# A decoder layer whose experts are run in two groups of streams, with PSUM banks handed out from one pool

### What is the reference?

```python
x = _layernorm(x + attn(x))                  # SELF, 16 query heads of 8, 4 key heads
x = _layernorm(x + xattn(x, ctx))            # CONTEXT makes its keys, CROSS attends
h = _rmsnorm(x, ln1_w)                       # ROPE: rotary attention
x = x + rope_attention(h) @ wo.T
h = _rmsnorm(x, ln2_w)
topw, topi = jax.lax.top_k(softmax(h @ gate_w.T), 2)     # topw divided by its sum
for e in range(8):
    g = jax.nn.silu(h @ w1[e].T) * (h @ w3[e].T)         # 128 -> 256
    out = out + (g @ w2[e].T) * wfull[:, e:e + 1]
x = _layernorm(x_in + x + out)
```

### What was edited?

The order of steps is another: the three attention blocks of streams 0 and 1 come earlier, and CROSS and ROPE of streams 2 and 3 later. The experts are run twice, once for streams 0 and 1 (`upA`, `downA`) and once for streams 2 and 3 (`upB`, `downB`), and all their stages stand in the same lists as those of attention; `upA.0` stands ahead of the last stages of step 13 (CROSS of stream 3), and `upB.0` behind those of step 15. The two products of a unit and group now lie in one bank (256 columns each). The first group takes SiLU as (1 + tanh(x/2)) x with two VectorE operations, its factor of a half being put into the routing weights; the second group takes SiLU and one operation. The eight banks have no fixed roles: a table gives each product its bank, and one count for each bank says how often it was read. Some small tiles are doubled. The last normalization of streams 0 and 1 and their store come before the second group's end. 35 warm matmuls stand in place of 27.

```diff
-EARLY_SPLIT = 3
-EARLY_ROUTED = 2
-EARLY_UP = 2
 FUSED = 2
-LAST_UNITS = 2
+GROUP = 2
+GROUPS = STREAMS // GROUP
+FIRST, SECOND = range(GROUPS)
+EXPERTS = 8
...
-ORDER = ((SELF, 0), (SELF, 1), (CONTEXT, 0), (SELF, 2), (CONTEXT, 1), (SELF, 3),
-         (CONTEXT, 2), (CROSS, 0), (CONTEXT, 3), (CROSS, 1), (CROSS, 2), (CROSS, 3),
-         (ROPE, 0), (ROPE, 1), (ROPE, 2), (ROPE, 3))
...
+ORDER = ((SELF, 0), (SELF, 1), (SELF, 2), (CONTEXT, 0), (CROSS, 0), (CONTEXT, 1), (CROSS, 1), (SELF, 3),
+         (ROPE, 0), (CONTEXT, 2), (ROPE, 1), (CROSS, 2), (CONTEXT, 3), (CROSS, 3), (ROPE, 2), (ROPE, 3))
...
+        "B1a.6 C3.4 B1a.7 A1.8 B1b.6 A2.8 B1b.7 B2.6 warm.17 A2.9 C1.6 warm.21 warm.7 warm.19 C2.6 A3.8 warm.1 C3.6 B2.7 A1.10 "
+        "A1.11 A3k.8 A2.10 A4a.8 A4b.8 C1.7 A3.9 A3.10 A2.11 A2.12 warm.12 C2.7 A5.8 warm.24 A3k.10 C3.7 warm.10 B1a.8 B1b.8 "
+        "A4a.10 A1.13 A3.11 A4b.10 A3.12 A4a.11 A4b.11 B2.8 warm.0 A5.10 C1.8 A2.13 B1a.10 A5.11 B1b.10 A3.13 warm.2 C2.8 "
+        "B1a.11 B1b.11 A4a.13 A4b.13 B2.10 B2.11 C1.10 C3.8 C1.11 C2.10 A5.13 C3.10 C2.11 E1.8 C3.11 B1a.13 E1.10 A1.14 B1b.13 "
+        "upA.0 upA.1 upA.2 B2.13 router.0 C1.13 A2.14 downA.0 C2.13 upA.3 C3.13 warm.13 upA.4 A3.14 A1.15 upA.5 A3k.14 A2.15 "
+        "downA.1 A4a.14 A4b.14 upA.6 A3.15 upA.7 warm.9 A3k.15 warm.25 upA.8 A4a.15 A5.14 A4b.15 downA.2 B1a.14 B1b.14 A5.15 "
+        "upA.9 B1a.15 B1b.15 downA.3 B2.14 upA.10 upA.11 C1.14 B2.15 downA.4 C2.14 C1.15 upA.12 C3.14 C2.15 upA.13 C3.15 upA.14 "
+        "upA.15 E1.14 downA.5 E1.15 warm.23 downA.6 router.1 upB.0 upB.1 upB.2 upB.3 upB.4 upB.5 downB.0 upB.6 downB.1 upB.7 "
...
+        "upB.8 upB.9 upB.10 downB.2 downB.3 upB.11 downA.7 upB.12 upB.13 downB.4 upB.14 downB.5 upB.15 downB.6 downB.7 warm.28",
...
+BANKS = ("0111223334 5556701234 5670145623 7104235160 3514260351 4762033551 4276553104 2227641072 5364572413 "
...
-    return stream_of(n) % 2
+    if kind_of(n) == CONTEXT:
+        return stream_of(n) % 2
+    return sum(kind_of(m) != CONTEXT for m in range(n)) % 2
...
+def times_read(table):
+
+    count, held = {}, {}
+    for output, bank in table.items():
+        count[output] = held.get(bank, 0)
+        held[bank] = count[output] + (output[0] != "warm")
+    return count
...
+        def is_read(*output):
+
+            return bank_read[table[output]], read_before[output] + 1
...
+            def take(*output):
+
+                if read_before[output]:
+                    pe.wait_ge(read_sem(*output), read_before[output])
+                return bank(*output)
...
+            def router(g):
+
+                pe.wait_ge(gate_done, 2)
+                for j in streams_of[g]:
+                    pe.wait_ge(*is_read("E1", step_of(ROPE, j)))
+                out_ = take("router", g)
+                for i, j in enumerate(streams_of[g]):
+                    o = out_[:, E * i:E * i + E]
+                    mm(o, hT_hi[:, cols(j)], gate_r[:, 0, :], start=True, stop=False)
+                    mm(o, hT_hi[:, cols(j)], gate_r[:, 1, :], start=False, stop=False)
+                    t = mm(o, hT_lo[:, cols(j)], gate_r[:, 0, :], start=False, stop=True)
+                t.then_inc(logits, 1)
+
+            def up(g, u):
 
                 e, f = u // FC, u % FC
-                if f == 0:
-                    pe.wait_ge(w13_split, e + 1)
+                tokens = tokens_of[g]
+                pe.wait_ge(w13_split, e + 1)
+                if u == 0:
+                    for j in streams_of[g]:
+                        pe.wait_ge(*is_read("E1", step_of(ROPE, j)))
+                both = take(("upA", "upB")[g], u)
                 for w in range(2):
-                    o = up_banks(u)[w][:, tokens]
-                    if u >= 3:
-                        pe.wait_ge(g_done, u - 1)
+                    o = both[:, H * w:H * w + H]
                     c = (2 * e + w) * F + f * P
                     mm(o, w13_hi[:, c:c + P], hT_hi[:, tokens], start=True, stop=False)
                     mm(o, w13_lo[:, c:c + P], hT_hi[:, tokens], start=False, stop=False)
-                    if u == 0 and tokens.stop == N:
-                        pe.wait_ge(hT_low, STREAMS)
                     t = mm(o, w13_hi[:, c:c + P], hT_lo[:, tokens], start=False, stop=True)
-                    if tokens.stop == N:
-                        t.then_inc(up_done, 1)
-
-            def up_piece(i):
-
-                u, tokens, outs = piece(i)
-                e, f = u // FC, u % FC
-                pe.wait_ge(w13_split, e + 1)
-                pe.wait_ge(g_done, n_units - LAST_UNITS - 1 + i // 2)
-                for w in range(2):
-                    c = (2 * e + w) * F + f * P
-                    mm(outs[w], w13_hi[:, c:c + P], hT_hi[:, tokens], start=True, stop=False)
-                    mm(outs[w], w13_lo[:, c:c + P], hT_hi[:, tokens], start=False, stop=False)
-                    mm(outs[w], w13_hi[:, c:c + P], hT_lo[:, tokens], start=False, stop=True).then_inc(up_done, 1)
-
-            def E1(n):
-
-
-                if kind_of(n) == ROPE:
-                    j = stream_of(n)
-                    if n == STEPS - 1:
-                        pe.wait_ge(gate_done, 2)
-                        pe.wait_ge(res, level(res, n))
-                        for i in range(EARLY_ROUTED):
-                            router(i)
-                    pe.wait_ge(h_done, level(h_done, n))
-                    pe.wait_ge(k_evac, level(k_evac, STEPS - 1))
-                    if j:
-                        pe.wait_ge(hT_low, level(hT_low, n - 1))
-                    nc.tensor.transpose(bQ[:, cols(j)], H2[:, j, :], ident[:, :]).then_inc(hT_done, 1)
-
-            def ahead(n):
-
-                u = n - (STEPS - EARLY_UP)
-                if u >= 0:
-                    pe.wait_ge(hT_low, EARLY_ROUTED)
-                    pe.wait_ge(s_max, level(s_max, STEPS - 1))
-                    pe.wait_ge(exp_done, level(exp_done, STEPS - 1))
-                    up(u, first_tokens)
+                t.then_inc(up_done[g], 1)
+
+            def up_a(u):
+                up(FIRST, u)
+
+            def up_b(u):
+                up(SECOND, u)
+
+            def down(g, e, j, out):
+
+                for f in range(FC):
+                    t = mm(out, G[(FC * e + f) % 4][:, cols(j)], w2_f[:, (e * FC + f) * P:(e * FC + f + 1) * P],
+                           start=(f == 0), stop=(f == FC - 1))
+                return t
+
+            def down_a(e):
+
+                pe.wait_ge(w2_ld, 16)
+                for f in range(FC):
+                    pe.wait_ge(*is_read("upA", FC * e + f))
+                o = take("downA", e)
+                for j in streams_of[FIRST]:
+                    t = down(FIRST, e, j, o[:, cols(j)])
+                t.then_inc(y_ready[FIRST], 1)
+
+            def down_b(e):
+
+                for f in range(FC):
+                    pe.wait_ge(*is_read("upB", FC * e + f))
+                if e < LAST:
+                    o = take("downB", e)
+                for i, j in enumerate(streams_of[SECOND]):
+                    if e == LAST:
+                        down(SECOND, e, j, take("downB", e, i)[:, 0:P]).then_inc(y_ready[SECOND], 1)
+                    else:
+                        t = down(SECOND, e, j, o[:, cols(i)])
+                if e < LAST:
+                    t.then_inc(y_ready[SECOND], 1)
 
             pe.wait_ge(idle_set, 1)
-            warm(WARM_FIRST)
...
-            for u in range(n_units - LAST_UNITS):
-                up(u, other_tokens if u < EARLY_UP else slice(0, N))
-                if u == 1:
-                    for j in range(EARLY_ROUTED, STREAMS):
-                        router(j)
-                if u % FC == FC - 1 and u // FC >= 1:
-                    down(u // FC - 1)
-            up_piece(0)
-            up_piece(1)
-            down(E - 2)
-            up_piece(2)
-            up_piece(3)
-            down(LAST, (0, 1))
-            down(LAST, (2, 3))
...
+            def tanh_a(u):
+
+                act.wait_ge(up_done[FIRST], u + 1)
+                if u >= 2:
+                    act.wait_ge(gated_done, u - 1)
+                nc.scalar.activation(sg[u % 2][:, tokens_of[FIRST]], bank("upA", u)[:, 0:H], ACT.Tanh, scale=0.5).then_inc(act_done[FIRST], 1)
...
+            def silu_b(u):
+
+                act.wait_ge(up_done[SECOND], u + 1)
+                if u >= 2:
+                    act.wait_ge(*is_read("upB", u - 2))
+                nc.scalar.activation(sg[u % 2][:, tokens_of[SECOND]], bank("upB", u)[:, 0:H], ACT.Silu).then_inc(act_done[SECOND], 1)
...
+            def mix_a(u):
+
+                dve.wait_ge(act_done[FIRST], u + 1)
+                if u >= 2:
+                    dve.wait_ge(*is_read("upA", u - 2))
+                V.scalar_tensor_tensor(gated[u % 2][:, :], sg[u % 2][:, tokens_of[FIRST]], 1.0, bank("upA", u)[:, 0:H], ALU.add, ALU.mult
+                                       ).then_inc(gated_done, 1)
+
+            def gate_a(u):
+
```

(193 more changed lines are left out.)

511 lines of the change are left out of this document (188 added, 323 removed), and 64 rows, old and new, of the table ORDERS.

### What did one profiled run look like?

One profiled execution on the slowest core, in us unless ns is written; L12 is line 12 of the kernel. 1 busy time (PEld: TensorE's weight loads), 2 busy tenths in 40 slices (PEclk: granted clock), 3 DMA queues, 4 the chain that ended last, 5 costly groups with the idle time before them and its releaser, 6 DMA issues.

```text
span 141.6 us, 2759 instructions; the slowest of 8 cores (140.0 to 141.6 us)
## 1 busy us (share of the span) xinstructions
PE 130.0 (92%) x917; PEld 96.5 (68%) x917; DVE 92.7 (65%) x303; ACT 87.1 (62%) x194; POOL 73.1 (52%) x124
## 2 busy tenths in 40 slices
PE   6899989999999999899989888879999999999950
PEld 2666746676667888788746454358899889889940
DVE  5067677988989598878999791361765514523782
ACT  2766878768969865975868478667733431322281
POOL 8663889694952927030847337519305347243301
PEclk9999999999999999999999999999999888899998
DMA  3765020297690000000000000000000000000002
GB/s 76 170 135 124 20 64 2 74 292 283 147 312 8 0 5 0 0 0 7 0 0 0 5 0 2 0 0 5 0 0 0 0 5 0 0 0 2 0 0 74
DMA packets 6967, 6.41 MB, mean 45 GB/s; under 512 B 1127, under 2 KB 6698, under 8 KB 6698
## 3 DMA queue, kind: packets, MB, share of 16 engines
q1 hardware_dynamic: 6248, 5.82, 15.3%
q10 hardware_dynamic: 706, 0.43, 1.0%
HBM read 4.93 MB, written 0.26 MB: 37 GB/s over the span
## 4 chain that ended last, share of the span: by engine, by line
PE 71%; DVE 13%; ACT 4%; SPq 3%; issue 3%; DMA 2%; POOL 1%; DVEq 0%
PE bank L752 10%; PE bank L596 6%; DVE negmax L1017 5%; PE bank L642 5%; PE bank L690 5%; PE bank L694 5%; PE bank L620 5%; PE bank L691 5%; PE bank L654 4%; PE bank L595 4%; PE bank L569 3%; PE bank L637 3%; PE bank L605 3%; DMA feat<-feat_cols 2%; PE bank L624 2%
## 5 line engine op out<-in xcount | busy, mean ns | idle before, releaser
L1017 DVE TENSOR_REDUCE negmax<-bank 128x4 f32<-128x512 f32 x48 | 30.8, 682 | 4.1 <-PE bank L596 3.8
L884 ACT ACTIVATE PT<-bank 128x512 f32<-128x512 f32 x48 | 26.0, 596 | 7.2 <-PE bank L620 4.1
L1261 POOL TENSOR_SCALAR_AFFINE_SELECT PT<-PT 128x512 f32<-128x512 f32 x32 | 19.7, 640 | 8.5 <-ACT PT L884 8.5
L1171 DVE TENSOR_TENSOR G<-sg,bank 128x512 f32<-128x512 f32 x14 | 9.6, 687 | 15.6 <-PE bank L694 12.7
L928 ACT ACTIVATE sg<-bank 128x512 f32<-128x512 f32 x14 | 8.3, 596 | 17.4 <-PE bank L694 17.4
L752 PEld LDWEIGHTS bank<-w_f,G 128*128 128x128 f32 x128 | 16.5, 203 | 0.7 <-DVE G L1196 0.2
L752 PE MATMUL bank<-w_f,G 128*128 128x128 f32 x128 | 16.9, 287 | 0.0
L596 PE MATMUL bank<-KD,Qs 128*128 128x512 f32 x32 | 16.9, 582 | 0.0
L777 ACT ACTIVATE Qs<-bank 128x512 fp32r<-128x512 f32 x24 | 14.0, 597 | 4.5 <-PE bank L605 2.6
L1279 POOL TENSOR_TENSOR rs_post<-rs_post,tab 128x2 f32<-128x2 f32 x8 | 5.7, 710 | 19.2 <-DVE rs_post L1088 19.2
L1354 POOL TENSOR_TENSOR acc<-acc,yw 128x512 f32<-128x512 f32 x5 | 6.4, 1272 | 13.0 <-DVE yw L1178 13.0
(11 more groups left out here) (188 smaller groups left out, 294.8 us busy)
## 6 DMA issues: line engine op xcount, KB each, us to landing
w_f<-w_in SPq DMA_DIRECT2D x1, 2048.0 KB, 10.8
KCD<-KC SPq DMA_DIRECT2D x16, 64.0 KB, 2.5
w_f<-w_in SPq DMA_DIRECT2D x1, 1024.0 KB, 7.8
XLT<-xT_in SPq DMA_DIRECT2D x4, 64.0 KB, 3.3
CLT<-cT_in SPq DMA_DIRECT2D x4, 64.0 KB, 3.2
XL<-x SPq DMA_DIRECT2D x4, 64.0 KB, 3.1
Wckv<-w_crosskv ACTq DMA_DIRECT2D x1, 128.0 KB, 3.9
b_rows<-bias_out SPq DMA_DIRECT2D x1, 128.0 KB, 2.6
```

What stands on the lines that cost most here:

```text
L884: nc.scalar.activation(PT[turn(n)][c][:, :], bT[c % 2][:, :], ACT.Exp, scale=SCALE).then_inc(exp_done, 1)
L1017: V.tensor_reduce(negmax[turn(n)][:, c, :], v3(bS[c % 2][:, :], P), AX.X, ALU.max, negate=True).then_inc(s_max, 1)
L1261: G_.affine_select(out=pt, in_=pt, pattern=[[0, 4], [1, P]], compare_op=ALU.is_ge, fill=0.0, base=0, channel_multiplier=-1).then_inc(causa ...
```

### What were the times without the change?

| | |
|---|---|
| time before, median of 3 runs | 141.62 us (141.61 to 141.89) |
| the profiled execution: span of its slowest core | 141.6 us (cores: 140.0 to 141.6) |
| PE busy, matmuls | 130.0 us (92%), x917 |
| PE weight loads busy | 96.5 us (68%) |
| DVE busy | 92.7 us (65%), x303 |
| ACT busy | 87.1 us (62%), x194 |
| POOL busy | 73.1 us (52%), x124 |
| mean granted TensorE clock, slowest core | 0.977 |
| chain that ended last | PE 71%, DVE 13%, ACT 4% |

### What happened to the run time?

The edit cost 2.4% of the run time.

| | before | after |
|---|---|---|
| time, median | 141.62 us (141.61 to 141.89) | 144.99 us (144.48 to 146.07) |
| ratio | | 1.024, 95% interval 1.020 to 1.028 |
| second measurement, another chip call | 141.65 us | 144.55 us, ratio 1.021 (1.019 to 1.023) |
| span of the profiled execution, slowest core | 141.6 us | 143.4 us |

The kernel became 3.4 us slower. The profiled execution of after took 145.08 us by the clock of the device and has a span of 143.4 us, so a time is about 1.7 us longer than its span. The two spans differ by only 1.8 us. With the same 1.7 us, a time of 141.62 us goes with a span of 139.9 us, which is that of core 1 of the kernel before (140.0 us, mean granted clock 0.994), while its slowest core (0.977) ran its experts at a lower clock. In the second measurement an execution of 141.64 us had cores of 139.0 to 139.9 us.

A forecast was written before the change was run, and what follows sets the result against it. Gaps in attention's TensorE work were to take half the experts, with TensorE and VectorE alike bounding the last three steps: 75 us for ten steps, 33 with the first group, 18 for the second, 7 for the end, 133 us (127 to 141).

The forecast's parts named there:

- attention to be ready for the first group near 75 us: Start of the sum: the first ten attention steps end near 75 us, before the first group's experts come in.
- the twelve attention steps take 95 us, nearly 8 us each: Attention before the change: 95 us for twelve steps, against an estimated 5.6 us of TensorE work in a rotary step.
- the 14 us of TensorE work taken for the rest: Attention's TensorE share in the last three steps, beside 18 us of first-group expert work.
- Three steps with the first group: Last three attention steps with half the experts: about 33 us, bound by TensorE (14 + 18) and VectorE (18 + 17) alike.
- The second group was to take 18 us: Experts of the second stream pair, after attention: about 18 us, from 108 until 126 us.
- The end was to take 7 us: Stretch behind the second group's experts: about 7 us, as before, to 133 us.
- The price on VectorE: First group's 32 operations of 256 columns, about 0.4 us each: about 13 us, with weighting and routing about 17.
- splitting costs TensorE less than 1 us: Experts' matmuls: 72 pairs of 256 columns, 0.11 us each, replace 512-column ones of 0.23 us, costing under 1 us.
- The rival that was named: Last six steps: single-pair attention overlaps less and waits behind VectorE's expert products, 3 us each, near 145 us; slower 0.17.

### Why was the prediction wrong?

The prediction was 133 us, faster, with a range of 127 to 141 us; the kernel took 145.0 us, 3.4 us more than the 141.6 us before.

**The main cause of the outcome.** The new order of attention steps makes the second pair of streams late. The last input of the experts comes at 117.9 us instead of 97.8 us, 20.1 us later. Against that, splitting the experts leaves 15.4 us less of TensorE work behind this point, and the end is 1.3 us shorter. What remains is the 3.4 us. That it is the order is shown by two runs of the changed kernel: with the old step order and the experts behind attention, the time from the first stream's first sum to the last expert input was 71.2 us (71.1 before, 91.7 after the change); with the new order and light filler matmuls in place of the experts, at a granted clock of 1.00, it was 87.5 us, of which up to 3.4 us may be the fillers' own. So 13 to 16 us of the lateness are the new order's own, with the assignment of PSUM banks that came with it, and 4 to 8 us come from the expert work mixed into the last steps.

**How the order does it.** A step takes 20 us or more from its first matmul to its output, in either kernel, and the next block of the same stream needs that output. The pace therefore depends on how many steps are under way: before, three or four at any time from 49 to 82 us; afterwards, two from 93.5 to 113.9 us. Before, the four streams stood in each other's gaps: from 20 to 80 us TensorE did 496 matmuls. With the first pair pushed ahead it did 425 of attention and 18 warm ones, and VectorE fell from 51.4 to 43.5 us busy. SELF of stream 3, which waits for nothing, started at 34.2 us instead of 18.7 us. By about 82 us both kernels had completed nine steps, but before the last three were well under way (two rotary steps had begun at 68.1 and 74.4 us), while afterwards two rotary steps had not begun (88.2 and 93.5 us).

**The step that failed.** The prediction took attention to be ready for the first group near 75 us, with ten of twelve steps done, from "the twelve attention steps take 95 us, nearly 8 us each". A mean spacing was used as if steps ran one behind the other and as if it did not depend on their order. Nine steps were done by 82 us, and the first pair's last expert input came at 83.0 us, 8.0 us later than assumed. It is not even true of the kernel before, where the ninth step ended at 82.8 us and the last three in the next 12 us, because they overlapped. The count does not close either: ten steps and three make thirteen of twelve. At 7.9 us each, 75 us is nine and a half steps, and the 14 us of TensorE work taken for the rest is two and a half at 5.6 us.

**The other terms.** Three steps with the first group were to take 33 us; they took 34.9 us (83.0 to 117.9), so the idea that half of the experts fits among the last steps was right in size. The second group was to take 18 us and took 21.2 us, as two of the first group's second products (about 0.9 us each by eight matmuls of 0.11 us) and the second group's routing product (0.7 us) stand behind the last input too. The end was to take 7 us, "as before", and took 4.3 us; but from the last matmul's end it was only 5.1 us before on the slowest core (136.5 to 141.6) and 5.6 us on core 1, so 7 us was too much even there. The terms as measured come to 143.4 us against 133, and the remaining 1.6 us is the difference between a span and a time, which a sum of spans leaves out. The price on VectorE was right: 0.42 us for 256 columns, against an estimate of 0.4. That splitting costs TensorE less than 1 us holds for the steps from one matmul to the next, 0.12 us for 256 columns; it does not hold for a whole kernel with both groups behind attention, as told below.

**The rival that was named.** The prediction named a time near 145 us for "attention of a single pair has fewer independent steps", with a chance of 0.17 for slower. The first half of that mechanism is what happened. For the second half, that VectorE makes attention wait behind expert products, the runs show nothing: with 6.6 us of these operations taken out, about half of the first group's products, the last expert input came at the same distance from the first sum, 91.7 us. That the named 145 us is also the measured time is in part luck: it came from 3 us more for each of six steps, while the ninth step ended at the same time as before and the whole 20 us arose behind it. The rival was held to be weak although its test was in the profile: the kernel before fills TensorE's gaps with the other streams, and the change takes exactly these away.

**What was not the cause.** Taking 18 warm matmuls out of attention's stretch left its length at 91.7 us on a core that kept its clock; the whole kernel took 146.8 us, as three cores' clocks fell. Waits for a free bank of the PSUM pool come to about 1.0 us up to 82 us by an estimate. No kernel ran with the new order and fixed banks, so this one is argued and not shown.

**What stays open.** With the old step order and both groups behind attention the kernel took 149.7 us against 143.9 us for the kernel before on that chip (ratio 1.037). Part of this is a granted clock of 0.91 in the slowest core's experts; on a core that had 1.00 there, the stretch from the last input to the last matmul took 41.7 us against 36.6 us in the kernel before, and the span was 144.4 against 140.0 us. The split, without one group inside attention, is thus a loss of some 4 to 5 us, part of it the lack of units started ahead; some 2 us of it stay unexplained. An order that keeps four streams under way and still frees one group early was not tried.

### What carries over to other kernels?

When work is moved into the gaps of a latency-bound stage, first ask what filled the gaps until then: pushing some streams ahead takes independent steps away from the others, and the last stream's finish, not the first pair's, sets the end. Forecast it from the length of one step and the number under way, never from a mean spacing. And compare counts of matmuls and weight-load time between two kernels, without fillers, before believing a busy share: 58 against 57 us of matmuls hid 496 against 425.

The Trainium skill says, in Perfetto Trace Analysis, Optimization Strategy, that a kernel may gain by interleaving stretches whose most-contended engines differ. The change is a case of it: before, VectorE was busy 51 us and weight loads 41 us of attention's 60, and in the experts 4 and 9 of 10 us. The mixing worked, with 156 matmuls instead of 75 in the window from 75 to 90 us, yet the kernel was slower, since the reordering that made it possible cost 13 to 16 us.

### What did the runs show of the hardware?

With the experts taken out of the last two attention steps the granted clock fell to 0.67 from 82 to 90 us and to 0.50, the lower of the two levels (1.2 GHz), from 90 to 100 us, where TensorE had 26 matmuls; the other seven cores had 0.50 to 0.67 there. With 46 filler matmuls in these steps it stayed at 1.00 and the kernel took 161.3 us instead of 169.2 us (on chips where the kernel before took 141.7 and 143.9 us). The Trainium skill describes this in TensorE: Matmul & The Clock Gate, What's actually happening: throttled is the default, and activity releases the throttle; these two runs agree.

The other way a clock fell does not look like that. In the kernel before, one core had 0.81 from 110 to 120 us with TensorE busy for all 10 us, and another core of the same execution 1.00 with the same work:

```profile
110.00:120.00 10.00, 10.00 (x61) 8.84 (x60) 3.95 (x6) 4.03 (x7) 5.26 (x5) 1.00 0.01 2
```

That cost the first core 2.1 us on the way to the last expert matmul (136.5 against 134.4 us). No run here shows why.

Filler matmuls in gaps cost attention nothing: without 18 of them a core that kept a clock of 1.00 had the same 91.7 us, while on three of the eight cores it fell to 0.81 to 0.84 in one stretch of 10 us.
